# A fused four-layer kernel: in the LoRA stage, the goals' subtraction before the queries' product, and the queries' gate before a copy of the keys

### Which function is being tuned?

```python
# layer 2 on x1, all rows
result = einsum('bsd,od->bso', x, base_w) + base_b
probs  = softmax(einsum('bsd,ed->bse', x, router_w) + router_b)
gate   = top 2 of 8 experts, renormalised
mid    = einsum('nd,edr->ner', x, lora_A) * gate[:, :, None]
out    = result + 2.0 * einsum('ner,erd->nd', mid, lora_B)
x2     = layernorm(x1 + out)
# layer 3, the part without recurrence, on x2
q    = silu(x2 @ Wq)                                  # 16 heads of 32
k    = x2 @ Wk;  k = k * rsqrt(sum(k * k, -1) + EPS)  # per head
v    = x2 @ Wv
beta = 2 * sigmoid(x2 @ Wbeta)
gate = sigmoid(x2 @ Wg1 @ Wg2)
# the recurrence's inner step needs  w * (b - (v - k))  less its mean over a head
```

### Which lines change?

VectorE: `targets` is called with `back` and not with `before`, directly ahead of `queries(back)`, and no longer at the head of the next round. ScalarE: the copy `kk` is taken out of `keys_turned` into a function of its own and called after `gate_inputs`. No instruction is added or taken away, and no wait is changed.

```diff
@@ ScalarE
                 spread(kT[b], bk[b][1]).then_inc(s["kT"][b].sem, 1)
+
+            def keys_by_chunk(b, i):
                 act.wait_ge(s["kn"][b].sem, s["kn"][b].now(i))
                 nc.scalar.copy(kk[b][:].rearrange("p (j g d) -> p g j d", j=HG, d=DH), by_chunk(kn[b][:])).then_inc(s["kk"][b].sem, 1)
...
                     keys_turned(*back)
                     gate_inputs(*back)
+                    keys_by_chunk(*back)
@@ VectorE
             for front, back, before in ORDER:
-                if before:
-                    targets(*before)
                 if back:
                     trail_x2(*back)
...
                         trail_x1(back[0], back[1] + 1)
+                    targets(*back)
                     queries(*back)
```

### What did one profiled run look like?

The page is one execution under the profiler, slowest core; times in us unless marked ns, Lnnn a source line. Parts: engine busy times, 40 slices in busy tenths (PEclk is TensorE's granted clock), DMA queues, the critical chain, the costliest instruction groups (busy, mean ns, idle before and its releaser), DMA issues. The chain is left out here.

```text
span 2672.0 us, 59064 instructions
## 1 busy us (share of the span) xinstructions
PE 2250.8 (84%) x23684; PEld 1946.7 (73%) x23684; DVE 1544.7 (58%) x3549; ACT 1116.9 (42%) x2103; POOL 861.7 (32%) x666
## 2 busy tenths in 40 slices
PE   7999983999994999994678994999999999999930
PEld 6778762777773889893446773999999899999930
DVE  4545553555542766666957633656655556655658
ACT  4334332555552322222441111555555555555523
POOL 0000000122211000003410476656665656666621
PEclk9999995888885876777999996999999999999965
DMA  2111103344448354333530002234235523233147
GB/s 106 39 38 38 39 22 118 138 168 178 176 154 205 92 159 105 92 95 117 173 124 12 1 2 94 64 134 140 79 136 190 196 89 139 88 130 133 40 172 284
DMA packets 154572, 300.44 MB, mean 112 GB/s; under 512 B 67097, under 2 KB 93209, under 8 KB 139645
## 3 DMA queue, kind: packets, MB, share of 16 engines
q1 hardware_dynamic: 108285, 181.71, 21.2%
q0 software_dynamic: 44480, 115.41, 12.7%
q10 hardware_dynamic: 1616, 0.62, 0.1%
HBM read 296.72 MB, written 106.27 MB: 151 GB/s over the span
## 5 line engine op out<-in xcount | busy, mean ns | idle before, releaser
L91 PE MATMUL bank<-routed_xh,routed_guh 128*128 128x256 f32 (+1 forms) x1536 | 437.7, 285 | 29.3 <-DVE routed_xl L2171 29.3
L92 PE MATMUL bank<-routed_xh,routed_gul 128*128 128x256 f32 (+1 forms) x1536 | 437.0, 284 | 0.0
L93 PE MATMUL bank<-routed_xl,routed_guh 128*128 128x256 f32 (+1 forms) x1536 | 434.9, 283 | 0.0
L2205 DVE TENSOR_TENSOR routed_gul<-routed_guf,routed_guh 128x2816 fp32r<-128x2816 f32 x64 | 197.9, 3092 | 250.7 <-ACT routed_guh L2148 250.7
L91 PEld LDWEIGHTS bank<-routed_xh,routed_guh 128*128 128x128 f32 (+1 forms) x1536 | 280.5, 183 | 37.7 <-issue 35.3
L2089 POOL DMA_INDIRECT routed_x<-mid_x,routed_xi x132 | 276.5, 2095 | 55.9 <-issue 53.5
L92 PEld LDWEIGHTS bank<-routed_xh,routed_gul 128*128 128x128 f32 (+1 forms) x1536 | 280.2, 182 | 2.0
L93 PEld LDWEIGHTS bank<-routed_xl,routed_guh 128*128 128x128 f32 (+1 forms) x1536 | 281.6, 183 | 0.0
L2098 POOL DMA_INDIRECT mid_y<-routed_y,routed_yi x132 | 138.9, 1052 | 246.7 <-ACT routed_y L2164 224.1
L2158 ACT CAST routed_ih<-routed_sil 128x256 fp32r<-128x256 f32 (+1 forms) x192 | 78.0, 406 | 240.4 <-DVE routed_sil L2210 240.4
L2148 ACT CAST routed_guh<-routed_guf 128x2816 fp32r<-128x2816 f32 x64 | 163.5, 2555 | 35.7 <-DMA routed_guf<-in_GU,routed_wi 35.6
(11 more groups left out here) (456 smaller groups left out, 5780.5 us busy)
## 6 DMA issues: line engine op xcount, KB each, us to landing
last_y<-mid_y SPq DMA_DIRECT2D x16, 1536.0 KB, 9.7
mid_ks<-ffn_kT SPq DMA_DIRECT2D x16, 1024.0 KB
mid_qs<-ffn_qT SPq DMA_DIRECT2D x16, 1024.0 KB
ttt_KQ<-mid_ks SPq DMA_DIRECT2D x16, 1024.0 KB, 6.9
ttt_KQ<-mid_qs SPq DMA_DIRECT2D x16, 1024.0 KB, 12.0
mid_te<-ffn_te SPq DMA_DIRECT2D x16, 264.0 KB, 4.1
ttt_te<-mid_te SPq DMA_DIRECT2D x64, 66.0 KB, 6.0
gla_xT<-in_xT SPq DMA_DIRECT2D x16, 256.0 KB, 3.2
```

Source lines behind the costliest of these rows:

```text
L91: pe.matmul(out, hi(c), whi(c), start=start and c == 0, stop=False, skip_group_check=True)
L92: pe.matmul(out, lo(c), whi(c), start=False, stop=False, skip_group_check=True)
L93: last = pe.matmul(out, hi(c), wlo(c), start=False, stop=stop and c == n - 1, skip_group_check=True)
L2205: nc.vector.tensor_tensor(gul[q][:].rearrange("p a c n -> p (a c n)"), guf[q][:], guh[q][:].bitcast(F32).rearrange("p a c n -> p (a c n)") ...
```

### What were the times without the change?

| | |
|---|---|
| time, median of 3 runs | 2649.17 us (2643.64 to 2650.5) |
| the profiled execution's own time | 2673.8 us |
| its span, first to last instruction | 2672.0 us |
| mean granted TensorE clock | 0.886 of full speed |
| busy in the span | PE 2250.8, PEld 1946.7, DVE 1544.7, ACT 1116.9, POOL 861.7 us |
| the stage, from gate product 1 to gate product 14 (13 rounds) | 282.54 us; PE 261.83, DVE 155.25, ACT 158.99, POOL 62.69 us busy; clock 0.89 |

### What did the forecast say?

TensorE, with its wait for `te` and its falling clock, was taken to set each round. Waits 28.0 us plus clock 21.6 us gave 49.6 us off 2649.2: forecast 2600 us, range 2586 to 2629.

### Faster or slower?

The kernel now needs 1.5% less time.

The changed kernel takes 2606.7 us, the median of 4 runs (2603.63 to 2613.42), against 2649.84 us for the kernel before (4 runs, 2643.64 to 2651.82). The ratio is 0.9845 with a 95% interval of 0.9818 to 0.9871: faster by 43 us, inside the forecast range and 6.7 us above the forecast. The profiled execution took 2608.55 us, with a span of 2606.8 and a mean granted clock of 0.899. The profiled execution of before (2673.8 us) counts as a slow one, so what is read off between these two profiles is laid beside two more executions of before further down.

A forecast was written before the change was run, and what follows sets the result against it.

The forecast's parts named there:

- The goals: VectorE starts `te` when Wv ends; TensorE's gate product follows the x2 transposes at once, without its 1.6 us wait.
- The copy and the low half: ScalarE's activations come 0.51 us earlier, VectorE's low half of x2 0.73; 48-column matmuls start 1.62 us earlier each round.
- the tie: Low half of x2 and TensorE's query transposes are ready within 0.1 us of each other, ahead of the 48-column matmuls.
- Rival 3: ScalarE's cast comes later, so TensorE waits for the low half of x2; 10.2 us less gain, 2610 us, chance 8%.
- The waits in the last rounds: TensorE's two long waits for `te`, in the stage's last two rounds, give back 2.9 and 2.7 us.
- The clock: TensorE's clock: no long falls (3.1 us each), short ones (1.5 us each) in 4 of 13 rounds; 21.6 us saved.
- rival 2: TensorE's clock falls stay, made by the short matmuls; only the waits' 28.0 us go: 2621 us, chance 13%.
- Rival 1: No clock falls left on TensorE in the 13 rounds: 55.6 us saved, 2594 us, chance 16%.
- Sum and carry-over: The stage's 49.6 us saving, carried unchanged from the profiled execution (2673.8 us) to the median of 2649.2: 2599.6 us.

The follow-up runs named there:

- the filled wait: Kernel before, with six extra 512-column matmuls put into TensorE's wait between x2 transposes and gate product: 2627.58 us, 0.988 of before.
- the two lines swapped: Changed kernel with the keys' twelve 512-column matmuls ahead of the twelve 48-column ones: 2587.54 us, 0.974 of before; with six more runs 2579.94 us, 0.9741.

### Why was the prediction right?

**The goals.** As predicted: `te` within 0.1 us of the end of Wv, the gate product 0.53 us behind the transposes (0.52 predicted), and its wait gone.

**The copy and the low half.** As predicted, to the tie: the 48-column matmuls start 0.05 us behind the low half's end (596.53 + 0.69, then 597.27), 1.55 us behind the gate product. Rival 3 would have had the cast late; it is 0.13 us behind the transposes. A round at the upper clock was to take 18.0 us and takes 17.99. By the single halves, VectorE's is worth 1.5 us of this and ScalarE's 0.1, or 0.5 where it stands alone.

**The waits in the last rounds.** The two waits came out as sized. From the transposes of x2 to the first 48-column matmul the round of 788.93 took 6.45 us and takes 3.54, 2.9 less (predicted 2.9), and there the low half does set the start. From the last matmul of Wv to the last gate product it was 3.92 us and is 1.24, 2.7 less (predicted 2.7). But the stretch from the 14th gate product to the stage's end became 9.6 us shorter between this pair of profiles (54.7 to 45.1) and not 5.6: the round from 788.93 on was at a mean clock of 0.74 before and is at 1.00 after, and I had counted falls only in the 13 rounds ahead of it. Between the second profiles of each kernel the same stretch gave 6.1 (51.85 to 45.75).

**The clock.** Predicted: no long fall, four short ones in 13 rounds, 21.6 us saved. Measured: no long ones in any of the four profiled executions; 2, 3, 6 and 4 short ones. In the profiled pair 27.6 - 2 x 1.6 = 24.4 us came back. The reason given, that the empty part of the stretch makes the clock fall more, is borne out by ScalarE's half and the filled wait, and rival 2, falls as before, is refuted. The number was a choice between bounds that no row fixed: that the four executions average 3.75 falls is in part luck. Rival 1, no fall at all, went too far: TensorE is busy without a gap, by the profile's count, in every one of the 13 rounds, and two still come down to a mean of 0.91. With the two lines swapped none of 26 does in two executions, with the same work and as little idle time, so in this kernel the place of the short matmuls decides on what is left. The Trainium skill, "TensorE: Matmul & The Clock Gate", section "What's actually happening", has the clock follow how busy the PE has been; by that rule and the profile's busy time these two kernels would not differ, and in the traces they do. The profile's busy time is modelled, so this does not show the rule itself to be wrong.

**Sum and carry-over.** Predicted 49.6 us for the stage. Measured 56.6 between the first profiles, of which 4.0 lie in the last rounds beyond their two waits, and 51.4 between the means of the table (376.5 of three, 325.1 of four). In time it is less: 2649.9 (mean of all 31 runs of before, without the profiled one of 2673.8) less 2604.2 (12 of after) is 45.6 us, with some 6 to either side by the spread of the runs (8.9 and 8.4 us each). The 6 us between stage and time are no more than that, so whether anything is given back in a later stage is not settled. That before's profiled execution lay 24.6 us above the median was rightly kept out of the sum: at the same 376 to 378 us in the stage, the three executions of before differ by 38 us in all and by 36 in the recurrence.

### What carries over to other kernels?

An engine's written order can put an operation whose data is ready behind one that waits for a long chain; look at the idle time ahead of the operation that stands in front, not only at the wait behind. A wait that lies next to short matmuls can cost more than its length: here 1.6 us of it went with falls of the clock that cost as much again, and filling the gap with long matmuls recovered most of them without shortening it. When no gap is left, the order of short and long matmuls is worth trying next: swapping two lines took the rest of the falls and made the fastest version here, 0.974 of the time before.

### What did the hardware show that I had not expected?

The recurrence stage, unchanged, takes 368 to 408 us from one execution to the next, at granted clocks of 0.84 to 0.73. Between the three executions of before it makes 36 of the 38 us by which they differ. What sets it from one execution to the next, no run here took apart.

The mask operation of VectorE on 128x8 elements (last row of the VectorE timeline above) takes 0.23 us after. Before, it took 1.08 to 1.09 us in each of 14 rounds, and it ended with GpSimd's product on 128x512 elements, which had started 0.13 us ahead of it. VectorE's and GpSimd's timelines of the kernel before, at the turn of rows 2 to 4:

```profile
574.80 1.09 DVE L968 TENSOR_SCALAR ffn_mask<-ffn_order,ffn_idf 128x8 f32<-128x8 f32 x1
```

```profile
574.67 1.18 POOL L828 TENSOR_TENSOR ffn_te<-ffn_te,ffn_w_all 128x512 f32<-128x512 f32 x1
```

Both end within 0.04 us (575.89 and 575.85). After the change GpSimd has `te` earlier and is done with this product at 597.18, ahead of the mask at 598.08. The halves of the change agree: with `te` as late as in ScalarE's half alone the mask takes 1.09 us, with `te` early, as in VectorE's half alone, 0.23; and in the first two rounds of before, where GpSimd has no such product yet, 0.23 too. That GpSimd's product held up the mask is what all these times suggest; no run took the two alone. VectorE's busy time of the 13 rounds falls from 155.3 to 146.7 us, but nobody waited for it.

SyncE's issue of the four transfers of `kk` takes 2.43 us and not 3.65 in the changed kernel, where it starts later in the round:

```profile
596.04 2.43 SPq L781 DMA_DIRECT2D mid_kk<-ffn_kk  x4
598.51 0.46 SPq L774 DMA_DIRECT2D mid_q<-ffn_q  x1
599.02 0.43 SPq L774 DMA_DIRECT2D mid_sg<-ffn_sg  x1
```

The stores follow one another almost without a gap, and end earlier behind the copy than I had allowed; in the waits from 486 to 725 us no engine waits for them. What made the four quicker, no run here took apart.
